# Selective scan: the state in bf16, and its product with C on VectorE instead of GpSimd

## The diff under test

The scan writes h in bf16, to buffers of half the size. The product h * C is issued on VectorE, right behind its scan, instead of on GpSimd; its semaphore is VectorE's. VectorE also waits, before it overwrites an h buffer, until ScalarE's copy of the last state two groups ago is done. The condition on `o_wo` keeps the old placement at this size (16 x 512 x 2 = 16384 bytes, and 8192 are needed).

```diff
-        o_h = alloc(2 * 2 * TQ * 4)
+        o_h = alloc(2 * 2 * TQ * 2)
...
-        h_all = [self.view(o_h + i * 2 * TQ * 4, F32, [128, 2, TQ])
+        h_all = [self.view(o_h + i * 2 * TQ * 2, BF16, [128, 2, TQ])
                  for i in (0, 1)]
...
                     if dd + ng > 0:
                         sem, val = hc_done.get(keyp2, ("c_ve", 0))
                         r.wait("ve", sem, val)
+                        r.wait("ve", "c_act", carry_done.get(keyp2, 0))
...
                     r.wait("act", "c_ve", hd)
-                    r.op("act", lambda e, hb=hb, idx=idx: e.activation(
-                        out=self.carry[:, idx:idx + G],
-                        in_=h_all[hb][:, :, TQ - 1], func=AF.Copy),
-                         inc="c_act")
-                    r.wait("gp", "c_ve", hd)
+                    carry_done[key] = r.op(
+                        "act", lambda e, hb=hb, idx=idx: e.activation(
+                            out=self.carry[:, idx:idx + G],
+                            in_=h_all[hb][:, :, TQ - 1], func=AF.Copy),
+                        inc="c_act")["c_act"]
                     if dd + ng > 0:
-                        r.wait("gp", "c_pe", ymm_done.get(keyp2, 0))
-                    hc = r.op("gp", lambda e, hb=hb, nbase=nbase:
+                        r.wait("ve", "c_pe", ymm_done.get(keyp2, 0))
+                    hc = r.op("ve", lambda e, hb=hb, nbase=nbase:
                               e.tensor_tensor(
                                   out=hc_all[hb], in0=h_all[hb],
                                   in1=cbc[:, nbase:nbase + G, :],
-                                  op=ALU.mult), inc="c_gp")["c_gp"]
-                    hc_done[key] = ("c_gp", hc)
+                                  op=ALU.mult), inc="c_ve")["c_ve"]
+                    hc_done[key] = ("c_ve", hc)
```

More of the change, by code:

```diff
@@ L364, in _mamba @@
         o_wi = alloc(2 * 8 * 128 * 2)
-        o_wo = o_cbc
+        if 16 * TQ * 2 >= 2 * 16 * 128 * 2:
+            o_wo = o_cbc
+        else:
+            o_wo = alloc(2 * 16 * 128 * 2)
         o_xpw = alloc(16 * 160 * 2)
@@ L545, in _mamba @@
             inp_done = {}
+            carry_done = {}
             h_done = {}
```

## What the kernel has to compute

```python
def _L0_attn_a_ref(x, ...):
    xb, zb = jnp.split(x @ in_proj_w, 2, axis=-1)
    xb = silu(causal_conv4(xb) + conv_b); zb = silu(zb)
    x_dbl = xb @ x_proj_w                       # dt, Bm (16), Cm (16)
    dt = softplus(x_dbl[..., :128] @ dt_proj_w + dt_proj_b)
    decay = exp(dt[..., None] * A)
    inp = dt[..., None] * Bm[:, :, None, :] * xb[..., None]
    # scan over tokens: h = decay * h + inp ; y = sum over n of h * C
    y = ys + xb * D
    return (y * zb) @ out_proj_w
...
x = x + _L0_attn_a_ref(_layernorm(x), ...)
x = x + _L0_ffn_ref(_layernorm(x), ...)
x = x + _L0_attn_b_ref(_layernorm(x), ...)
x = x + _L0_ffn_ref(_layernorm(x), ...)
```

## The kernel as it stood

| | before |
|---|---|
| time, median of 2 | 7316.09 us (7309.12 to 7323.06) |
| profiled execution: its time, its span | 7338.46 us, 7336.9 us |
| VectorE (DVE) busy | 3237.7 us, 44% |
| TensorE (PE) busy | 2592.7 us, 35% |
| GpSimd (POOL) busy | 1475.6 us, 20% |
| ScalarE (ACT) busy | 1388.3 us, 19% |
| chain that ended last: scan, L635 | 16% of the span |
| the same: exponentials, L609 | 9% |
| the same: product v * B, L621 | 8% |
| the same: product h * C, L651 | 2% |

### Profiler output for the unedited kernel

One profiled execution on the slowest core, in us unless ns is written; L12 is line 12 of the kernel. 1 busy time (PEld: TensorE's weight loads), 2 busy tenths in 40 slices (PEclk: granted clock), 3 DMA queues, 4 the chain that ended last, 5 costly groups with the idle time before them and its releaser, 6 DMA issues.

```text
span 7336.9 us, 35210 instructions; the slowest of 8 cores (7295.8 to 7336.9 us)
## 1 busy us (share of the span) xinstructions
PE 2592.7 (35%) x8941; PEld 941.7 (13%) x9120; DVE 3237.7 (44%) x2868; ACT 1388.3 (19%) x2282; POOL 1475.6 (20%) x716
## 2 busy tenths in 40 slices
PE   3211115211115111133111120087943434345978
PEld 1000001000002000011000000033421111112433
DVE  0366661566662566643666642012035555654011
ACT  1122221222221222212222201221110101000210
POOL 1133331133330233320333321100002122221000
PEclk8655557655558555567555555598876666667989
DMA  7300004100002000012000037922320000001324
GB/s 110 58 0 0 0 0 79 36 0 0 0 4 66 23 0 0 0 26 66 0 0 0 0 57 116 128 61 45 70 40 0 0 0 0 0 0 15 77 43 108
DMA packets 691335, 226.16 MB, mean 31 GB/s; under 512 B 680122, under 2 KB 680253, under 8 KB 687552
## 3 DMA queue, kind: packets, MB, share of 16 engines
q1 hardware_dynamic: 555552, 168.14, 10.0%
q0 software_dynamic: 135584, 55.76, 6.7%
HBM read 241.73 MB, written 37.88 MB: 38 GB/s over the span
## 4 chain that ended last, share of the span: by engine, by line
DVE 40%; PE 24%; ACT 13%; DMA 12%; issue 6%; POOL 3%; DVEq 2%; ACTq 0%; SPq 0%; POOLq 0%; PEldq 0%
DVE AR L635 16%; ACT AR L609 9%; DVE AR L621 8%; PE ps L876 6%; PE ps L846 5%; DVE AR L1013 4%; DVE AR L1053 3%; DVE AR L1006 2%; DVE AR L489 2%; PE ps L1081 2%; POOL AR L651 2%; PE ps L461 2%; PE ps L301 2%; PE ps L980 2%; DMA AR<-ip_bf 2%
## 5 line engine op out<-in xcount | busy, mean ns | idle before, releaser
L651 POOL TENSOR_TENSOR AR<-AR 128x1024 bf16<-128x1024 f32 x512 | 1086.0, 2121 | 2913.2 <-DVEq L63 2913.2
L660 PE MATMUL ps<-AR 128*128 128x512 bf16 x1004 | 509.8, 608 | 2754.6 <-POOL AR L651 2754.6
L635 DVE TENSOR_TENSOR_SCAN AR<-AR 128x1024 f32<-128x1024 f32 x512 | 1173.5, 2292 | 39.2 <-issue 2.1
L621 DVE TENSOR_TENSOR AR<-AR 128x1024 bf16<-128x1024 bf16 x512 | 570.4, 1114 | 868.0 <-ACT AR L609 863.2
L609 ACT ACTIVATE AR<-AR 128x511 f32<-128x511 f32 x1024 | 673.9, 705 | 1.1 <-issue 1.1
L643 ACT ACTIVATE AR<-AR 128x2 f32<-128x2 f32 x512 | 104.7, 204 | 2105.9 <-DVEq L63 2105.9
L846 PE MATMUL ps<-AR 128*128 128x512 bf16 x2008 | 454.4, 383 | 125.6 <-DVE AR L336 111.4
L1067 POOL TENSOR_TENSOR AR<-AR 128x2048 bf16<-128x2048 bf16 x64 | 276.4, 4319 | 1024.8 <-DVE AR L1039 930.8
L660 PEld LDWEIGHTS ps<-AR 128*128 128x128 bf16 x1024 | 70.2, 104 | 3192.8 <-issue 3192.8
L876 PE MATMUL ps<-AR 128*128 128x512 bf16 x2007 | 469.6, 397 | 14.3 <-DMA AR<-w2s 11.6
L1081 PE MATMUL ps<-AR 128*128 128x512 bf16 x512 | 220.3, 586 | 659.8 <-POOL AR L1067 634.3
(11 more groups left out here) (92 smaller groups left out, 2340.1 us busy)
## 6 DMA issues: line engine op xcount, KB each, us to landing
AR<-w1s SPq DMA_DIRECT2D x128, 256.0 KB, 3.0
AR<-w2s SPq DMA_DIRECT2D x32, 1024.0 KB, 6.7
AR<-ip_bf SPq DMA_DIRECT2D x96, 256.0 KB, 2.9
AR<-bc_hbm SPq DMA_DIRECT2D x4, 4096.0 KB, 13.6
AR<-op_bf SPq DMA_DIRECT2D x24, 512.0 KB, 4.3
X<-x_fm SPq DMA_DIRECT2D x1, 8192.0 KB, 28.7
AR<-in_proj_w POOLq DMA_DIRECT2D x32, 256.0 KB, 5.1
ip_bf<-AR SPq DMA_DIRECT2D x32, 256.0 KB, 2.9
```

The lines of the kernel that those rows point to most:

```text
L621: e.tensor_tensor(out=inp_all[0], in0=v[b].unsqueeze(1) .broadcast_to([128, G, TQ]), in1=bbc[:, nbase:nbase + G, :], op=ALU.mult))
L635: e.tensor_tensor_scan(out=h_all[hb].rearrange("p a b -> p (a b)"), data0=dec_all[gb].rearrange("p a b -> p (a b)"), data1=inp_all[0].rear ...
L651: e.tensor_tensor(out=hc_all[hb], in0=h_all[hb], in1=cbc[:, nbase:nbase + G, :], op=ALU.mult), inc="c_gp")["c_gp"]
L660: e.matmul(self.bank(b, TQ), self.ident[:], hc_all[hb][:, n, :], start=(ng == 0 and n == 0), stop=(ng == NG - 1 and n == G - 1)),
```

## Forecast, written ahead of the run

The prediction took a loop through VectorE and ScalarE to bound groups inside a tile, with GpSimd's product awaited only at a tile's end. 220 us and 100 us made 320 us less, 7316 - 320 = 6996 us; likeliest 6995, range 6955 to 7060 us.

## On the chip

New time over old: 0.9647, so faster.

The changed kernel takes 7049.03 us (median of 11 runs, 7041.98 to 7140.44), and the kernel before takes 7322.43 us (median of 10 runs). The ratio is 0.9647, 95% interval 0.9605 to 0.969: 3.5% faster. Against 7322.43 us that is 258 us less (227 to 289 us). The forecast was 6995 us, with a range from 6955 to 7060 us. The median lies inside the range and near its slow end. The ratio is estimated from the single runs and isn't the quotient of the two medians (0.9627); by it, the time is 0.9647 x 7322.43 = 7064 us, just beyond the range. Here and in the experiments the medians are over all executions, and the ratios leave out the slow ones, in which the cores of one die ran longer at a lower granted clock (one of ten of the first experiment, one of four each of the last two).

What follows compares the result with a forecast made beforehand.

Steps and rivals of the forecast that it cites:

- the prediction's mechanism: Inside tiles, h * C moves into VectorE's idle 1.77 us and v * B shortens; at tile ends the product finishes sooner.
- the way to a slower kernel that was named: Scan pays for its bf16 output: 3.0 instead of 2.29 us, 364 us more, ending at 7360 us; slower: chance 0.02.
- GpSimd's silence: Inside a tile, with no GpSimd product running, v * B takes 0.69 us instead of 1.18 us.
- The term inside the tiles: v * B shortens by 0.49 us in 7 of 8 groups, 448 of 512: 220 us less.
- the ring: Inside a tile: VectorE scan 2.29 us, ScalarE state copy and two exponentials 1.32 us, then VectorE's v * B.
- The term at a tile's end: Matmuls wait for h * C; on VectorE it ends 1.57 us sooner after the scan, 64 times: 100 us less.

Runs made afterwards that it cites:

- the first experiment: The changed kernel with the product h * C put back on GpSimd, h still bf16: 7346.0 us, ratio 0.9976 to the kernel before.
- the last two: The changed kernel without VectorE's added wait for the carry copy, 7031.28 us; the changed kernel with h in float32 again, product on VectorE, 7130.82 us.

## Afterwards

### Why the prediction's mechanism held and its sum was too large

**The main cause.** The kernel became faster because VectorE's products are no longer held by GpSimd. GpSimd's product h * C, on which VectorE's next v * B did not wait by a semaphore, held VectorE's product v * B until it had ended. With the multiply put back on GpSimd and everything else of the change kept, the kernel took 7346.0 us (ratio to before 0.9976, 0.9943 to 1.0008), v * B was back at 1.11 us and the step of a group back at 5.56 us. With the multiply on VectorE and one more, unread, multiply added on GpSimd it took 7495.04 us, and v * B took 1.62 us in place of 0.69 us. In both and in the kernel before, v * B ended 0.54 to 0.55 us after GpSimd's product wherever it overlapped with it, with one exception in over 1300 groups. The Trainium skill has the rule, SBUF — State Buffer, Who interferes with whom: a VectorE instruction with two SBUF inputs contends with a GpSimd instruction that reads SBUF, through ports that are an exclusive lock, and the order of issue decides who blocks. By that rule, the traces agree, in both directions: in the kernel with the added multiply GpSimd's product was recorded with 2.63 us in place of 2.12 us when VectorE's h * C had started 0.05 us before it, and in the 8 groups in which GpSimd had started first it took 2.12 us and h * C 2.35 to 2.37 us in place of 0.69 us. That it is these ports was not tested apart; what the runs show is the hold and its order.

**What was right.** The prediction put h * C at 0.69 us on VectorE, inside the 1.77 us in which VectorE waited for the exponentials. It took 0.69 us, and 0.91 us of idle time were left. It left the scan at 2.29 us with a bf16 output, and it stayed there, so the way to a slower kernel that was named (a scan of 3.0 us) didn't come true. It said that v * B falls from 1.18 to 0.69 us through GpSimd's silence, and it did. The two products in bf16 also agree with the Trainium skill, VectorE: DVE Perf Modes, The perf-mode tier table, which gives a two-input product on bf16 in SBUF twice the rate of one on float32: 0.69 us here against 1.23 us with h, one of the two inputs, in float32, 1.8 times.

**The term inside the tiles was mis-sized: 0.49 us for each of 448 groups, 220 us.** This is the step of the prediction that failed. The step of a group fell by 0.42 us, from 5.56 to 5.14 us, and the 448 steps by 180.9 us. The product v * B itself became shorter by the 0.49 us. But the prediction took its start after the exponentials to be unchanged, and so put at nothing the wait that the change adds for ScalarE's copy of the last state. That wait is long met, but it stands behind the blocking one, so VectorE works it off before every v * B: the gap grew from 0.16 to 0.24 us. Without that one wait the gap was 0.16 us, the step 5.07 us, exactly 0.49 us below 5.56, and the kernel took 7031.28 us (ratio 0.956, 0.9522 to 0.9597). The 448 steps were then 216.1 us shorter than before, of the 220 us forecast, so 35 us of the 39 us missing are this wait: 448 x 0.07 = 31 us in the regular steps, the rest in the irregular ones. Of irregular steps, over 0.1 us above the median, there are 22 before, 42 after, and 30 after without the wait; median and mean differ by 0.014, 0.031 and 0.021 us. A late ScalarE was hidden before, in the case that was read, since v * B had to wait for GpSimd anyway; after, nothing hides it. That this explains the 8 that are left over the 22 wasn't tried.

**How the prediction saw the ring was also not quite right.** It said that inside a tile a group was bound by VectorE and ScalarE, with GpSimd beside them. The 5.56 us were set through GpSimd: scan 2.29, to GpSimd's start 0.29, product 2.12, to v * B's end 0.54, and to the next scan 0.32 us. The ring through ScalarE would have allowed 5.07 us. The sum was the same by either reading, but not what an added wait costs: put on v * B while GpSimd's product holds it, in the kernel with the multiply back on GpSimd, the third wait cost nothing (5.56 us with it and without it).

**The term at a tile's end was a little too large: 1.57 us, 64 times, 100 us.** The product started 0.25 us after the scan where the prediction took 0.15 us. The matmuls moved up by 1.47 us in the passage read, and the mean step between tiles fell from 11.37 to 9.93 us, 1.44 us, 86.7 us over the 60 passages inside the quarters. Without the added wait it was 9.84 us, and these steps 92.2 us less in all. The four tile ends at the end of a quarter were counted too, about 6 us, and are too few to be seen. That this is the product's length on the path was shown with h in float32 on VectorE: the product took 1.23 us, the step inside a tile stayed at 5.14 us and the step between tiles grew by 0.53 us, to 10.46 us.

**The sum.** The forecast was 320 us less. By the ratio 258 us went, by the medians 7322.43 - 7049.03 = 273 us, and in the traces 267.1 us between the first and the last scan. Of the 53 us missing there, 39 us are the term inside the tiles and 14 us that at a tile's end. Without the added wait 303.1 us went between the scans. The bf16 h is worth about 0.53 x 64 = 34 us (an estimate from the traces), the rest is the move off GpSimd.

### What to carry to other kernels

An engine beside the critical path can sit on it without a semaphore. Where an instruction takes longer in one place than in another (0.69 and 1.18 us here) look at what GpSimd does in its time, and compare the ends: if it ends a fixed time after GpSimd's instruction, wherever it starts, it is probably held by it, and work moved off GpSimd may be cheap on VectorE if it fits in an idle stretch. Once that is gone, a wait behind the blocking one can cost in every turn of the loop, here about 0.07 us: leave out those that another wait covers. To put the blocking one last might save as much; that wasn't tried.

### What the runs showed of the hardware that was not expected

- A wait that is long met still cost 0.07 us on VectorE's queue when it stood behind the blocking wait (two waits: gap 0.16 us, three: 0.24 us). Whether it would cost nothing ahead of it wasn't tried.
- The hold lasts to the other's end and is not a slower rate: v * B took 1.18, 1.11, 0.90 and 1.62 us, and each time its end lay 0.54 or 0.55 us behind the end of GpSimd's product, less than the 0.69 us that it takes alone.
- Who starts first decides: with an added multiply on GpSimd, h * C that started 0.05 us ahead kept its 0.69 us and GpSimd's product took 2.63 us; where GpSimd's had started 0.31 us ahead, it kept its 2.12 us and h * C took 2.37 us.
- GpSimd's product took the same 2.12 us with h in float32 as in bf16 (means 2121 and 2118 ns over 512), while on VectorE the type made 1.23 or 0.69 us of it.
